# Gram matrices of 2,048 batches: four 32-row column tiles of TensorE instead of two 64-row ones, and a batch to a partition in the store

### What does this kernel compute?

```python
# r_x: (2048, 64, 128) float32
IU, JU = np.triu_indices(64, k=1)
gram = jnp.einsum('bfd,bgd->bfg', x, x)   # 2048 matrices of 64 x 64
return gram[:, IU, JU]                    # (2048, 2016): the part above the diagonal
```

### What does the change do?

A unit is now 32 batches (a 1 MB load, 8 KB in a run), four may be loaded ahead, and the batches of a unit are taken from four places 32 batches apart. Each quarter `q` of the batches has its own 32 PSUM partitions. A batch's Gram matrix takes two matmuls, each with 32 stationary columns: rows 0 to 31 against all 64 columns, and rows 32 to 63 against columns 32 to 63 alone. PSUM, `gram_sb` and `square` hold 96 columns a batch instead of 128 rows and columns shared by two. After VectorE's transpose a whole batch lies on one partition, so that one output tile `rows` replaces `upper` and `lower`, with eight buffers. GpSimd does all packing in the loop, ScalarE only moves (four copies of half the size a unit), and SyncE issues one store for each group of 128 batches, five groups late, between its loads. The last group's packing is spread over GpSimd, ScalarE and VectorE, and its store cut in four. TensorE alternates one unit of transposes with one of Gram products, all of them inside its loop.

```diff
-    FPP = 8
+    Q = P // BLK
+    FPP = 16
     UB = P * FPP // F
+    M = UB // Q
+    GU = BLK // M
+    UNITS = B // UB
+    GROUPS = UNITS // GU
-    UNITS = B // UB
-    PAIRS = UB // 2
-    GU = BLK // PAIRS
-    XS, TS, XTS, GS, QS = 8, 4, 4, 4, 2
+    STEPS = 2
+    TB = FPP // STEPS
+    PARTS = 2
+    MP = M // PARTS
+    GP = GU * PARTS
+    J = F + HF
+    XS, XTS, GS, QS = 4, 2, 4, 2
+    RS, LAG = 8, 5
+    BG = QS
...
-    x_units = x.rearrange("(u b) (g t) d -> u (b g) (t d)", b=UB, t=FPP)
-    out_stores = out.rearrange("(s g b h) n -> s h b g n", g=SG, b=BLK, h=2)
+    MIXED = [piece for pair in zip(UPPER, LOWER) for piece in pair] + UPPER[len(LOWER):]
+    x_units = x.rearrange("(s q u m) (g t) d -> s u (m g) q (t d)", q=Q, u=GU, m=M, t=FPP)
+    out_groups = out.rearrange("(s p) n -> s p n", p=P)
...
-        gram_sb = sb("gram_sb", [P, 2, F, BLK])
+        gram_sb = sb("gram_sb", [P, 2, J, BLK])
+        rows = sb("rows", [P, RS, NOUT])
-        xt_ps = ctx.enter_context(nc.psum_tensor("xt_ps", [P, TS, FPP, HP], fp32))
-        gram_ps = ctx.enter_context(nc.psum_tensor("gram_ps", [P, GS, F, PAIRS], fp32))
+        xt_ps = ctx.enter_context(nc.psum_tensor("xt_ps", [P, STEPS, 2, TB, HP], fp32))
+        gram_ps = ctx.enter_context(nc.psum_tensor("gram_ps", [P, GS, N], fp32))
...
+        def store(eng, done, n, begin, end):
+            eng.dma_start(out_groups[n, :, begin:end], rows[:, n % RS, begin:end]).then_inc(done, 16)
...
+            for n in range(GROUPS - 1):
+                pool.wait_ge(swapped, n + 1)
+                rows_free(pool, n)
+                pack(pool, nc.gpsimd.tensor_copy, packed, n * NP, n, MIXED)
...
+            for n in range(GROUPS):
+                for k in range(GU):
+                    if n * GU + k >= XS:
+                        sp.wait_ge(transposed, 2 * STEPS * (n * GU + k - XS + 1))
+                    sp.dma_start(x_sb[:, k % XS, :], x_units[n, k]).then_inc(loaded[k % XS], 16)
+                if n >= LAG:
+                    sp.wait_ge(packed, (n - LAG + 1) * NP)
+                    store(sp, stored[(n - LAG) % RS], n - LAG, 0, NOUT)
+            for n in range(GROUPS - LAG, GROUPS - 1):
+                sp.wait_ge(packed, (n + 1) * NP)
+                store(sp, stored[n % RS], n, 0, NOUT)
+            n = GROUPS - 1
+            sp.wait_ge(packed_last, len(LOW_A))
+            sp.wait_ge(packed_low, len(LOW_B))
+            store(sp, stored_last, n, N0, NOUT)
+            sp.wait_ge(packed_first, len(UP_A))
+            store(sp, stored_last, n, 0, place(0, UC1))
+            sp.wait_ge(packed_last, len(LOW_A) + len(UP_C))
+            store(sp, stored_last, n, place(0, UC2), N0)
+            for s in range(RS):
+                sp.wait_ge(stored[s], 16 * len(range(s, n, RS)))
+            sp.wait_ge(stored_last, 64)
...
             def transpose_unit(turn, k):
                 pe.wait_ge(loaded[k % XS], 16 * (turn * (PBODY // XS) + k // XS + 1))
-                pe.wait_ge(moved, 2 * (turn * PBODY + k) + 2)
-                pe.sem_inc(begun, 1)
-                transposes(k, 0, FPP)
+                for n in range(STEPS):
+                    pe.wait_ge(moved, 2 * (STEPS * (turn * PBODY + k) + n) + 2)
+                    pe.sem_inc(begun, 1)
+                    for t in range(TB):
+                        c = (n * TB + t) * D
+                        for half in range(2):
+                            p0 = half * HP
+                            last = nc.tensor.transpose(xt_ps[:, n, half, t, :], x_sb[p0:p0 + HP, k % XS, c:c + D],
+                                                       ident[p0:p0 + HP, p0:p0 + HP])
+                            if t == TB - 1:
+                                last.then_inc(transposed, 1)
             def gram_unit(turn, k):
-                pe.wait_ge(moved, TS + 2 * (turn * PBODY + k + 1))
-                pe.wait_ge(evicted, turn * PBODY + k + 1)
-                for m in range(PAIRS):
-                    for h in range(2):
-                        xb = xt_sb[:, k % XTS, (2 * m + h) * F:(2 * m + h + 1) * F]
-                        last = nc.tensor.matmul(gram_ps[h * F:(h + 1) * F, k % GS, :, m], xb, xb,
-                                                start=True, stop=True)
-                last.then_inc(grams, 1)
-                    gram_unit(turn, k)
+                pe.wait_ge(moved, 2 * STEPS * (turn * PBODY + k + 2))
+                for part in range(PARTS):
+                    n = k * PARTS + part
+                    pe.wait_ge(evicted, (turn * PBODY + 1) * PARTS + n + 1)
+                    for m in range(MP):
+                        for j0, i0 in ((0, 0), (F, HF)):
+                            for q in range(Q):
+                                c = (q * M + part * MP + m) * F
+                                last = nc.tensor.matmul(products(n)[q * BLK:(q + 1) * BLK, j0:j0 + F - i0, m],
+                                                        xt_sb[:, k % XTS, c + i0:c + i0 + HF],
+                                                        xt_sb[:, k % XTS, c + i0:c + F], start=True, stop=True)
+                    last.then_inc(grams, 1)
...
             pe.wait_ge(ident_ready, 1)
-            pe.wait_ge(loaded_head, 16)
-            pe.wait_ge(moved, 2)
-            pe.sem_inc(begun, 1)
-            transposes(0, 0, FPP // 2)
-            pe.wait_ge(loaded[0], 16)
-            pe.sem_inc(begun, 1)
-            transposes(0, FPP // 2, FPP)
-            transpose_unit(0, 1)
-            gram_unit(0, 0)
-            with pe.Fori(0, PTURNS - 1) as turn:
-                for k0 in range(STEP, STEP + PBODY, STEP):
-                    step(turn, k0)
-            for k0 in range(STEP, PBODY, STEP):
-                step(PTURNS - 1, k0)
+            pe.wait_ge(zeroed, 2)
+            with pe.Fori(0, PTURNS) as turn:
+                for k in range(PBODY):
+                    transpose_unit(turn, k)
+                    gram_unit(turn, k - 1)
             gram_unit(PTURNS - 1, PBODY - 1)
...
         def _(act):
-            def move_unit(turn, k):
-                act.wait_ge(transposed, 2 * (turn * BODY + k + 1))
-                if not (known(turn) and turn * BODY + k < XTS):
-                    act.wait_ge(grams, turn * BODY + k - XTS + 1)
-                b = 2 * k % TS
-                dst = xt_sb[:, k % XTS, :].rearrange("d (h c t) -> d h c t", h=2, t=FPP)
-                nc.scalar.copy(dst, xt_ps[:, b:b + 2, :, :].rearrange("d h t c -> d h c t")).then_inc(moved, 2)
...
-            act.sem_inc(moved, TS)
+                for k in range(XTS):
+                    dst = xt_sb[:, k, :].rearrange("d (q h c n t) -> d n h q c t", q=Q, h=2, n=STEPS, t=TB)
+                    for n in range(STEPS):
+                        for half in range(2):
+                            act.wait_ge(transposed, 2 * (STEPS * (turn * XTS + k) + n) + half + 1)
+                            if n == half == 0 and not (known(turn) and turn * XTS + k < XTS - 1):
+                                act.wait_ge(grams, PARTS * ((turn - 1) * XTS + k + 2))
+                            src = xt_ps[:, n, half, :, :].rearrange("d t (c q) -> d q c t", q=Q)
+                            nc.scalar.copy(dst[:, n, half, :, :, :], src).then_inc(moved, 1)
...
+            def evict_group(turn, g):
+                for k in range(GP):
+                    dve.wait_ge(grams, (turn * BG + g) * GP + PARTS + k + 1)
+                    if k == 0 and not (known(turn) and turn == 0):
+                        dve.wait_ge(swapped, turn * BG + g - 1)
+                    nc.vector.tensor_copy(gram_sb[:, g, :, k * MP:(k + 1) * MP], products(k)).then_inc(evicted, 1)
+                dve.wait_ge(evicted, GS + PARTS + (turn * BG + g + 1) * GP)
+                if not (known(turn) and turn == 0):
+                    dve.wait_ge(packed, (turn * BG + g - QS + 1) * NP)
+            def swap(g, j0, j1, done):
+                nc.vector.transpose(square[:, g, j0 * HF:j1 * HF].rearrange("p (j i) -> p j i", j=j1 - j0),
+                                    gram_sb[:, g, j0:j1, :]).then_inc(done, 1)
+            def body(turn, groups):
+                for g in groups:
+                    evict_group(turn, g)
+                    swap(g, 0, J, swapped)
+            body(0, range(BG))
+            with dve.Fori(1, TURNS - 1) as turn:
+                body(turn, range(BG))
```

More of the change, by code:

```diff
@@ L55, in build, with place @@
     LOWER = rows_of(1, 0, HF - 2) + [(1, HF - 2, 1)]
[L57 to L62, removed]
-    x_units = x.rearrange("(u b) (g t) d -> u (b g) (t d)", b=UB, t=FPP)
-    out_stores = out.rearrange("(s g b h) n -> s h b g n", g=SG, b=BLK, h=2)
+    MIXED = [piece for pair in zip(UPPER, LOWER) for piece in pair] + UPPER[len(LOWER):]
+    NP = len(MIXED)
+    LC, UC1, UC2 = 15, 13, 22
+    LOW_A = rows_of(1, 0, LC - 1) + [(1, LC - 1, 1)]
+    LOW_B = rows_of(1, LC, HF - 3) + [(1, HF - 3, 1), (1, HF - 2, 1)]
+    UP_A = rows_of(0, 0, UC1 - 1) + [(0, UC1 - 1, 1)]
```

(136 more changed lines are left out.)

34 lines of the change are left out of this document (7 added, 27 removed).

### Where does the old version spend its time?

One profiled execution on the slowest core, in us unless ns is written; L12 is line 12 of the kernel. 1 busy time (PEld: TensorE's weight loads), 2 busy tenths in 40 slices (PEclk: granted clock), 3 DMA queues, 4 the chain that ended last, 5 costly groups with the idle time before them and its releaser, 6 DMA issues.

```text
span 231.6 us, 14918 instructions
## 1 busy us (share of the span) xinstructions
PE 210.1 (91%) x6154; PEld 199.6 (86%) x6154; DVE 159.0 (69%) x179; ACT 171.4 (74%) x236; POOL 173.1 (75%) x499
## 2 busy tenths in 40 slices
PE   6677899999999999999999999999999999999700
PEld 5676899999999999999999999999999999999700
DVE  0127477788786767677787767676778767666992
ACT  0563379696978877796969787787959597777882
POOL 1000077898979797989979797979889796979980
PEclk9999999999999999999999999999999999999975
DMA  6999689999999999999999999999999999998075
GB/s 173 405 413 377 205 285 348 361 378 390 391 417 413 415 413 413 414 407 416 413 408 397 416 409 413 409 416 413 411 373 375 418 389 415 366 404 231 6 200 156
DMA packets 22878, 83.80 MB, mean 362 GB/s; under 512 B 3152, under 2 KB 3856, under 8 KB 22864
## 3 DMA queue, kind: packets, MB, share of 16 engines
q1 hardware_dynamic: 19184, 69.06, 76.9%
q0 software_dynamic: 3584, 14.45, 17.6%
q10 hardware_dynamic: 96, 0.13, 0.2%
HBM read 67.11 MB, written 16.52 MB: 361 GB/s over the span
## 4 chain that ended last, share of the span: by engine, by line
PE 82%; DMA 8%; ACT 4%; issue 3%; SPq 1%; ACTq 0%
PE gram_ps L222 52%; PE xt_ps L204 31%; DMA x_sb<-x 8%; ACT lower L139 3%; ACT upper L139 1%; ACT xt_sb L260 0%; SPq L178 0%; SPq L174 0%; SPq L173 0%; ACTq L132 0%; SPq L177 0%; ACTq L269 0%; ACTq L257 0%
## 5 line engine op out<-in xcount | busy, mean ns | idle before, releaser
L260 ACT COPY xt_sb<-xt_ps 128x1024 f32<-128x1024 f32 x128 | 123.5, 1016 | 48.4 <-issue 36.3
L222 PE MATMUL gram_ps<-xt_sb 128*64 128x64 f32 x4096 | 134.9, 224 | 3.5 <-issue 3.5
L222 PEld LDWEIGHTS gram_ps<-xt_sb 128*64 128x64 f32 x4096 | 125.7, 138 | 8.1 <-issue 3.8
L308 DVE COPY gram_sb<-gram_ps 128x512 f32<-128x512 f32 x128 | 82.0, 676 | 61.8 <-PE gram_ps L222 61.8
L139 POOL COPY upper<-square 128x216 f32<-128x216 f32 (+7 forms) x197 | 91.5, 464 | 30.0 <-DVE square L318 28.7
L204 PE MATMUL xt_ps<-ident,x_sb 64*128 64x64 f32 x2048 | 80.9, 228 | 3.9 <-DMA x_sb<-x 3.7
L204 PEld LDWEIGHTS xt_ps<-ident,x_sb 64*128 64x128 f32 x2048 | 71.7, 141 | 9.6 <-issue 5.1
L318 DVE STREAM_TRANSPOSE square<-gram_sb 128x2048 f32<-128x2048 f32 x32 | 74.0, 2311 | 5.0 <-ACT upper L139 2.3
L139 POOL COPY lower<-square 128x124 f32<-128x124 f32 (+3 forms) x240 | 69.7, 290 | 3.7
L139 ACT COPY upper<-square 128x252 f32<-128x252 f32 (+4 forms) x75 | 44.0, 587 | 1.1
L120 POOL DMA_DIRECT2D out<-upper x28 | 15.0, 540 | 18.2 <-ACT upper L139 18.2
(11 more groups left out here) (3 smaller groups left out, 0.3 us busy)
## 6 DMA issues: line engine op xcount, KB each, us to landing
x_sb<-x SPq DMA_DIRECT2D x127, 512.0 KB, 8.9
out<-upper POOLq DMA_DIRECT2D x28, 380.0 KB, 6.1
out<-lower POOLq DMA_DIRECT2D x28, 124.0 KB, 7.3
out<-upper SPq DMA_DIRECT2D x2, 380.0 KB, 3.9
out<-upper SPq DMA_DIRECT2D x4, 190.0 KB, 2.6
x_sb<-x SPq DMA_DIRECT2D x2, 256.0 KB, 3.0
out<-lower SPq DMA_DIRECT2D x2, 124.0 KB, 3.7
out<-lower SPq DMA_DIRECT2D x2, 62.0 KB, 2.0
```

What stands on the lines that cost most here:

```text
L222: last = nc.tensor.matmul(gram_ps[h * F:(h + 1) * F, k % GS, :, m], xb, xb, start=True, stop=True)
L260: nc.scalar.copy(dst, xt_ps[:, b:b + 2, :, :].rearrange("d h t c -> d h c t")).then_inc(moved, 2)
L308: nc.vector.tensor_copy(gram_sb[:, g % 2, :, m:m + PAIRS], gram_ps[:, k % GS, :, :]).then_inc(evicted, 1)
```

### How fast was the old version?

| | before |
|---|---|
| time of the profiled execution | 233.38 us |
| its span in the trace | 231.6 us |
| PE busy (x6154 instructions) | 210.1 us, 91% |
| PEld busy | 199.6 us, 86% |
| DVE busy | 159.0 us, 69% |
| ACT busy | 171.4 us, 74% |
| POOL busy | 173.1 us, 75% |
| HBM read and written | 67.11 and 16.52 MB |

### What did the forecast say?

The prediction took the DMA engines to set the pace: 203 us for 83.8 MB at 413 GB/s, about 4 us until the first megabyte is in and 5 us for the last packing and store, 212 us in all, range 203 to 229.

### Did it help?

Run time went up by 2.6%.

The kernel after took 240.42 us (median of 4 runs, 239.34 to 243.02) against 234.18 us before: 1.026 times the time before, 95% interval 1.018 to 1.035. It is slower, by 2.6% (whether by more than 2% the interval leaves open), where 212 us had been forecast. The profiled execution took 239.71 us, its span is 237.9 us.

The account below looks back on a forecast made before the run.

Parts of the forecast that it names:

- The pace of TensorE: TensorE's steady loop: 15 ns a Gram record, 3.0 us a megabyte, so that the DMA engines still set the pace.
- The rival: Gram records on TensorE keep 30.5 ns whatever their width: 5.0 us a megabyte, 337 us; slower by over 1% had chance 0.21.
- Copies: ScalarE's four moves, 2.1 to 2.6 us a megabyte, and GpSimd's 33 pieces, about 290 ns each, stay off the path.
- About 4 us until the first megabyte is in: Start of the kernel: about 4 us until the first megabyte is loaded, added to the transfer time.
- The 83.8 MB at 413 GB/s are 203 us: All transfers of the kernel: the DMA engines move 83.8 MB at 413 GB/s, taking 203 us.
- The change fills that end: End of the kernel: five held stores, some 10 us, fill the time of the last group's multiplying, swapping and packing.

### Why was the prediction wrong?

**The main cause.** The prediction added 203 us for all bytes at 413 GB/s, 4 us at the start and 5 us at the end to 212 us. The kernel took 240.42 us, because the change doubles TensorE's Gram instructions (a batch takes two matmuls, 128 records a megabyte instead of 64). Their columns are cheap, but their number is not. With a batch's two matmuls made one of as many columns, which leaves out the right values of the lower part but keeps all copies, loads and stores, the kernel took 219.71 us, inside the range given (203 to 229), although TensorE's pace hardly moved (2.61 us a megabyte instead of 2.72). Of the 20.8 us between the two spans, 8.1 had been won by the time at which 12 MB had moved, 6.8 came between 48 and 80 MB, and the rest in the other stretches. Put against 421 GB/s, the best rate kept up for long, the kernel after lost 13.4 us until 12 MB, 16.2 us from there to 80 MB and 9.2 us at the end; the sum of the prediction had 4, 4 (203 us against the 199 that the bytes take at 421 GB/s) and 5.

**The pace of TensorE: right in size, not in what it set.** The prediction took 15 ns for a Gram record in one of four tiles and 3.0 us a megabyte, so that the DMA engines would set the pace; it was 12.0 ns and 2.72 us. The rival, a record keeping its 30.5 ns at 337 us, did not happen. But from 40 to 73 us, while the stores were held back and loads moved alone, TensorE waited for no load and the engines moved 368 GB/s. With GpSimd issuing each store at once they moved 393 instead of 367 from 40 to 60 us. Holding stores back for the end costs this stretch part of the engines' rate, which the prediction put at nothing.

**Copies: right.** ScalarE's four moves took 2.05 us a megabyte (2.1 to 2.6 said), GpSimd's 33 pieces 294 ns each (290 said); after 40 us TensorE waited 2.4 us for ScalarE.

**"About 4 us until the first megabyte is in": the first step that failed.** The term for the start held only the first load. The whole first pass through TensorE's loop runs at the pace at which its code arrives: 16 KB, 128 records, in about 4.9 us where the steady pace needs 2.2. With five such packets the sixth unit's transposes began at 32.2 us instead of some 20 (6.0 + 5 x 2.72). Against 421 GB/s, 13.4 us were lost by 12 MB; before the change 10.3. With the first turn written out ahead of the loop, so that the same code is fetched twice, the span grew by another 12.4 us (in one run); with half the Gram instructions the fifth unit came 8 us sooner. Moving all turns into the loop did save the code of a prologue, but the loop's own 640 records are more than the 448 of the prologue and loop of before. The Trainium skill ("Runtime: NRT & Kernel Launch", "Instruction fetch mechanics") says that an engine's code comes in blocks of 16 KiB and that the cost of crossing a block's end is mostly hidden. The blocks agree with this trace; that they are hidden does not hold here, with three stops of 1.2 to 2.1 us.

**"The 83.8 MB at 413 GB/s are 203 us": the second.** A rate taken from a good stretch was used for the whole. It held, and more, from 24 to 48 MB, with 421 GB/s and over in the best slices. But every transfer ends in sixteen shares, and one of them fell 1.07 us further behind with each group of 128 batches; from 149 us on loads waited for it: 353 GB/s, 10.7 us lost from 48 to 80 MB where the kernel before lost 3.5. That kernel had the same thing at 0.36 us a group, and its dip to 373 GB/s in the thirtieth slice may have been a sign of it. Half the Gram instructions brought the drift to 0.25 us a group and the loss to 3.9 us. Nothing else that was tried ended the drift: stores through GpSimd's queue (239.78 us with the stores held back, 237.55 with each issued at once), stores issued three groups late instead of five (244.38), a store in four parts (240.33), loads in 4 KB runs (240.77).

Two things limit this. The fall in the rate seems to take both the drift and the stores in the loads' queue: with the stores in GpSimd's queue the shares drifted as far, 3 to 7 us, and the engines still moved 389 and 397 GB/s from 149 to 205 us, about as much as with half the Gram instructions (394); what this won was mostly lost again at the end. And that the drift goes with the number of TensorE's instructions rests on one kernel, which also halves the weight loads and starts 8 us sooner. By what way these instructions slow one share is not in the trace and stays open. Every time here is of an execution whose instructions were recorded, so that the recording itself, whose records grow with the instructions, is not excluded.

**"The change fills that end": right.** From 80 MB to the end 9.2 us were lost instead of 15.0. The five held stores of about 1 MB, put at some 10 us, are 12.5 us at 413 GB/s. With the last share 7 to 9 us behind the others, they themselves ended late (the fourth at 224.6 us for fifteen shares, at 232.2 for all), so that less was won than the end could give; with half of the Gram instructions and the share less behind, 5.9 us were lost.

### What carries over to other kernels?

Cost a change to TensorE by instructions as well as by columns: more records in a loop mean more code in its first pass, and here three of the five packets of 16 KB held the engine for 1.2 to 2.1 us each. The start of a kernel needs its own sum, with the bytes of each engine's first pass, and a loop's first turn counts in full. Stores held back to fill the end leave the transfers before them to the loads alone, at the pace of the engine that takes them. When a DMA queue is full but its GB/s fall, compare the first and the last end of one transfer: if they drift apart, whatever waits for whole transfers waits for the slowest share, and the engines' busy share (0.98 here) does not show it. Another queue for the stores raised the rate here and left the drift.

### What did the runs show of the hardware?

- Four column tiles of 32 take a Gram record of 64 or 32 columns every 12.0 ns, weight load included; two tiles of 64 took 30.5 ns. With one matmul of 96 columns in place of one of 64 and one of 32, the 64 weight loads of a megabyte took 1.31 us, 20.5 ns each: the same columns in 14% less time.
- The loop's 640 records of code (five packets of 16 KB) were read once and not again in the fifteen turns that followed.
- A load of 8 KB runs has packets of 309 ns, one of 4 KB runs 159 ns: 26.5 against 25.8 bytes a ns. Those 3% did not show in the time (240.42 and 240.77 us).
- One share of the transfers falls behind group by group while the engines are full, in the kernel before as well (0.36 us a group), and more with more TensorE instructions (1.07 us; 0.25 with half the Gram instructions). From 40 to 73 us, with TensorE setting the pace, a load's shares ended 0.3 to 1.6 us apart, without growing.
